# Issuing one gather of a mixture of experts later in GpSimd's queue

**Profile.** The page is one execution under the profiler, slowest core; times in us unless marked ns, Lnnn a source line. Parts: engine busy times, 40 slices in busy tenths (PEclk is TensorE's granted clock), DMA queues, the critical chain, the costliest instruction groups (busy, mean ns, idle before and its releaser), DMA issues. The chain is left out here.

```text
span 811.7 us, 11414 instructions
## 1 busy us (share of the span) xinstructions
PE 613.8 (76%) x3747; PEld 460.3 (57%) x3747; DVE 560.7 (69%) x1014; ACT 506.0 (62%) x1020; POOL 605.4 (75%) x428
## 2 busy tenths in 40 slices
PE   7859999799997999967868726999443861589842
PEld 5427667487674876756657515766333750457531
DVE  5488989899898998999989588232116569822210
ACT  2478999787987889978896485433113369122400
POOL 6069999989999899998989382778860035378875
PEclk9969999799998999989999955999785995589967
DMA  5065855647455575655552093533334004153332
GB/s 158 10 203 159 253 190 158 216 158 248 168 193 179 169 234 169 191 199 201 198 182 104 2 280 85 156 36 41 40 28 108 1 1 110 25 150 43 40 37 26
DMA packets 71131, 104.52 MB, mean 129 GB/s; under 512 B 15545, under 2 KB 49122, under 8 KB 71074
## 3 DMA queue, kind: packets, MB, share of 16 engines
q1 hardware_dynamic: 59122, 93.58, 36.4%
q0 software_dynamic: 11264, 8.66, 8.0%
q10 hardware_dynamic: 688, 1.57, 0.7%
HBM read 90.12 MB, written 13.63 MB: 128 GB/s over the span
## 5 line engine op out<-in xcount | busy, mean ns | idle before, releaser
L415 POOL TENSOR_TENSOR product<-state,c_all 128x1024 f32<-128x1024 f32 x128 | 301.6, 2393 | 18.3 <-DVE state L734 14.4
L946 PE MATMUL m_psum<-ident,product 128*128 128x128 f32 x1024 | 138.1, 281 | 10.7 <-DVE state L734 5.7
L946 PEld LDWEIGHTS m_psum<-ident,product 128*128 128x128 f32 x1024 | 118.5, 145 | 32.8 <-issue 14.9
L734 DVE TENSOR_TENSOR_SCAN state<-decay,carry,m_psum 128x1024 f32<-128x1024 f32 x56 | 129.5, 2336 | 6.8 <-issue 4.1
L734 DVE TENSOR_TENSOR_SCAN state<-decay,m_psum 128x1024 f32<-128x1024 f32 x56 | 125.9, 2276 | 8.7 <-PE m_psum L970 3.3
L526 ACT ACTIVATE drive_T<-dtu_T,b_T 128x128 f32<-128x128 f32 x416 | 130.0, 393 | 1.2 <-PE m_psum L970 1.1
L548 ACT ACTIVATE decay<-dt,decay_rate 128x1024 f32<-128x1024 f32 x112 | 126.6, 1142 | 5.7 <-DVE state L734 4.1
L1460 ACT ACTIVATE f_f_T<-f_psum,f_b_T 128x512 f32<-128x512 f32 x64 | 44.0, 687 | 134.8 <-PE f_psum L1719 134.8
L1401 POOL DMA_INDIRECT f_got<-f_table,f_tokens x64 | 65.4, 1021 | 56.8 <-DVE f_tokens L1570 40.7
L840 PE MATMUL m_psum<-xn_T,w_tap 128*128 128x512 f32 (+2 forms) x128 | 69.4, 656 | 16.9 <-DVE dt L679 15.2
L970 PE MATMUL m_psum<-ident,drive_T 128*128 128x128 f32 x544 | 72.6, 277 | 9.2 <-DVE state L734 8.9
(11 more groups left out here) (261 smaller groups left out, 1074.9 us busy)
## 6 DMA issues: line engine op xcount, KB each, us to landing
c_all<-cb_dram SPq DMA_DIRECT2D x128, 512.0 KB, 4.2
b_all<-cb_dram SPq DMA_DIRECT2D x16, 512.0 KB, 5.1
f_table<-f_rows SPq DMA_DIRECT2D x2, 2176.0 KB, 12.3
X<-in_L_attn_a_x SPq DMA_DIRECT2D x4, 512.0 KB, 7.3
f_w_raw<-in_L_ffn_fc2s SPq DMA_DIRECT2D x1, 2048.0 KB, 17.8
between<-f_f SPq DMA_DIRECT2D x1, 2048.0 KB, 9.4
X<-between SPq DMA_DIRECT2D x4, 512.0 KB, 6.0
out<-f_f SPq DMA_DIRECT2D x1, 2048.0 KB, 9.4
```

Source lines behind the costliest of these rows:

```text
L415: pool.tensor_tensor(product[:, n % RING, :], state[:, n % RING, :], c_all[:, n % RING, :], ALU.mult).then_inc(product_ready, 1)
L734: dve.tensor_tensor_scan(state[:, n % RING, :], flat(pair(n)) if alone else decay[:, n % RING, :], lone_drive[:, made(n, "lone") % LONES, ...
L946: last = pe.matmul(psum[:, Y + i // BT, i % BT * P:(i % BT + 1) * P], product[:, n % RING, i * P:(i + 1) * P], ident[:], start=(s == 0 and ...
```

**Old kernel.**

| what | value |
|---|---|
| median of three runs | 815.0 us |
| span of the profiled execution | 811.7 us |
| GpSimd (POOL) busy | 605.4 us, 75% |
| TensorE (PE) busy | 613.8 us, 76% |
| L1401 gathers | 64, 1,021 ns each on GpSimd's queue |
| L1411 scatter-adds, first and second mixture | 32 and 32, 1,570 and 1,574 ns each |
| mean granted TensorE clock | 0.875 |

**Task.**

```python
x = x + mamba(layernorm(x))
x = x + ffn(layernorm(x))
x = x + attention(layernorm(x))
x = x + ffn(layernorm(x))

# ffn
scores = (jnp.tanh(xf @ gate_w.T) + 1.0) * 0.5
vals, idx = jax.lax.top_k(scores.T, k)              # k = 512 rows for each of 8 experts
y = layernorm(xf[flat_idx].reshape(k, n, d))
h = gelu(jnp.einsum('knd,nfd->knf', y, fc1s) + b1s)
o = (jnp.einsum('knf,ndf->knd', h, fc2s) + b2s) * kept_w[:, :, None]
out = xf.at[flat_idx].add(o.reshape(k * n, d))
```

**Modification.** One number of the list moves: 19 gathers instead of 20 are issued ahead of expert 0's scatter-adds, the numbers ahead of the experts 1 to 5 stay (3, 3, 2, 2, 2), and one gather, the 32nd, is issued between the scatter-adds of the experts 5 and 6. So each gather from the 20th on takes the place of the one behind it. It applies to both mixtures.

```diff
     GROUPS = ((0, 1), (1, 2), (2, 4), (4, E))
-    SHARE = (20, 3, 3, 2, 2, 2, 0, 0)
+    SHARE = (19, 3, 3, 2, 2, 2, 1, 0)
     BY = room["BY"]
```

**Predicted.** The prediction took GpSimd's queue of gathers and scatter-adds to pace the stretch in both mixtures. It added delays of 8.8 us (first mixture) and 7.4 us (second, 1.25 us saving included) to 815.0, giving 831.2 us, range 828.0 to 834.5.

**After the run.** New time over old: 1.0201, so slower.

The kernel after takes 831.0 us (median of five runs, 829.98 to 832.47) where the kernel before takes 815.0 us (median of five, 813.35 to 817.38): a ratio of 1.0201, with a 95% interval of 1.0181 to 1.022, so it is slower, by about 2%. The profiled execution took 832.47 us, with a span of 830.7 us.

A forecast was written before the change was run, and what follows sets the result against it.

The forecast's parts named there:

- The engines' order makes expert 6 wait for expert 7's gather: TensorE turns expert 7's rows before expert 6's second layer, so expert 6's scatter-adds also wait for the last gather.
- The gather's start and landing: GpSimd's moved gather starts 0.30 us behind expert 5's scatter-adds; TensorE can start 2.61 us after the gather's start.
- The size per mixture: Delay before expert 6's scatter-adds, reaching the end: 8.8 us in the first mixture, 7.4 us in the second.
- Expert 7 was forecast to follow expert 6 with the same spacing: Expert 7 keeps its spacing behind expert 6; X reloads only when every scatter-add has landed, so both delays reach the end.
- No saving at the front of the first mixture, about 1.25 us in the second: Ahead of GpSimd's first scatter-add: first mixture waits for VectorE's rows, saving nothing; second waited only for issue, saving 1.25 us.
- the wait for expert 6's own last gather: That gather slips behind a group of scatter-adds too; TensorE's wait should fit before expert 5's turn.
- The way to the other side: Moved gather only fills the idle 2.48 us before expert 6, TensorE's wait off the path: 813.8 us; chance of faster 0.02.

**Why the prediction was right.**

The forecast was 831.2 us (828.0 to 834.5), slower, and the kernel took 831.0 us against 815.0 us. The main cause is the place of the last gather of expert 7, behind expert 5's scatter-adds: expert 6, which does not use it, waits for it, and GpSimd stood idle for 10.8 and 10.2 us before expert 6's scatter-adds in the two mixtures, against 2.6 and 2.5 us before. With the other 31 gathers where they were before, moving the last one alone there gave 830.8 us, against 813.7 us for the kernel before beside it. With 19 gathers first and the last one left ahead of expert 5's scatter-adds the kernel took 815.39 us, no measurable difference.

1. **The engines' order makes expert 6 wait for expert 7's gather: right.** TensorE turns expert 7's rows before expert 6's second layer. After the change, in the second mixture, the second layer's inputs were ready at 791.55 us and it began at 802.53 us, behind the turn at 801.62 us. The Trainium skill says in "TensorE: Matmul & The Clock Gate", section "The mechanism", that matmuls keep program order in start and end; by that rule a ready second layer can't pass the waiting turn, and the trace agrees. With expert 6's second layer put first on TensorE alone, and GpSimd's queue as in the kernel after, the time fell to 822.42 us, from 831.0 us.

2. **The forecast named TensorE alone, but VectorE holds expert 6 too: a link left out.** Its program scales expert 7's rows ahead of expert 6's bias. With only TensorE's order changed, the bias came right behind that scaling, at 799.67 us, although its second layer was done at 792.78 us, and GpSimd still idled 5.92 us before expert 6's scatter-adds. As TensorE's wait covers this one in the kernel after, the sum did not suffer.

3. **The gather's start and landing: right.** The moved gather was forecast to start 0.30 us behind expert 5's scatter-adds, and TensorE 2.61 us behind the gather's start. The trace shows 0.30 us and 2.69 us in the second mixture, 0.31 and 2.67 us in the first. By the fit in the Trainium skill's "DMA: Bandwidth & Descriptors", section "Anatomy of one DMA — SWDGE (gpsimd) path", 2.0 us plus the bytes at 436 GB/s, a gather of 128 rows of 544 bytes would take an estimated 2.2 us; the trace's figure is longer and is the one that counts.

4. **The size per mixture: a little small.** Forecast were 8.8 us and 7.4 us, the second with 1.25 us saved at its front. Measured from expert 5's first scatter-add to expert 7's, the first mixture lost 9.2 us, and the second 9.0 us less 1.1 us at its front, that is 7.9 us. The term that was mis-sized is expert 6's second layer, taken at the duration it had before: it went from 5.16 to 5.77 us in the first mixture and from 4.87 to 5.20 us in the second. In the stretch from the turn to its end the granted clock was 0.61 after and 0.68 before in the first mixture, 0.68 and 0.72 in the second. That the change made it slower is not shown: with 19 gathers first and the last one left in its place, these matmuls took 6.18 and 5.71 us. Expert 7 was forecast to follow expert 6 with the same spacing; it followed by 9.69 us instead of 9.98 us in the first mixture and by 9.62 instead of 9.69 us in the second. The medians (16.0 us apart, forecast 16.2) sit below the sum of these two profiles (17.1 us), by less than the spread of the runs, so the near hit of the total is partly luck.

5. **No saving at the front of the first mixture, about 1.25 us in the second: right.** GpSimd's idle time ahead of the first scatter-add grew from 2.33 to 3.62 us in the first mixture. In the second, the stretch from the first gather to expert 5's scatter-adds shrank by 1.1 us. The forecast that the wait for expert 6's own last gather, which also comes later, fits before expert 5's turn was right too: TensorE waited 8.32 and 9.23 us for it, and expert 5's scatter-adds still started 0.30 us behind the gather ahead of them.

6. **The way to the other side, the gather hidden in an idle gap with the waits off the path (813.8 us): did not happen.** The gather does fit the gap that the landing of scatter-adds leaves, but its reader does not keep up. With the order changed on both TensorE and VectorE, so that each finishes expert 6 before it takes expert 7's rows, expert 6's scatter-adds started with 1.19 us of idle time behind the gather, yet expert 7's waited 7.85 and 7.78 us, and the time was 822.97 us. So the loss has two layers. The order accounts for about half of it (831.0 to 822.97 us). The other half is expert 7's own chain behind the late gather, 4.8 and 5.3 us late in the two mixtures. The forecast had not priced that second layer.

**What to carry to other kernels.**

Before a load is issued later to fill a gap in a queue, look for its readers in each engine's program and for what stands behind them: a wait at the head of an in-order engine delays work that never touches the load. Then price the reader's own chain too, from the load to its last store. Here the gap was about 2.5 us, and the delay was 9 us with the waits in both programs and still about 5 us with the reader's chain alone. A gap is worth filling with a load only if what the load feeds has that much slack.

**What was unexpected.**

A gather between two groups of scatter-adds costs much less than its 0.95 to 1.02 us and the 0.30 us of issue, since each group waits for the one before it to land: GpSimd idled 2.57 us there with no gather between, and 1.24 us behind one gather. In the kernel before, one group of four followed the next by 9.69 us with no gather between in the second mixture (790.96 to 800.65), by 9.98 us in the first (592.54 to 602.52), and by 10.11 us with two (572.59 to 582.70); with one gather, in the kernel that moves the last gather alone, it was 9.80 us (572.66 to 582.46). A third costs about a full place: 11.34 us (540.96 to 552.30 in the kernel before). So GpSimd gains little by taking a first or second gather out of such a gap.

Work behind a wait of TensorE also ran slower. With both engines' orders changed, expert 7's eight first-layer matmuls took 5.18 us, shortly behind 5.57 us of idle TensorE, and the granted clock in them was 0.71. In the kernel before they took 3.60 us straight behind other matmuls, at a granted clock of 1.00. These 1.6 us lie in expert 7's own chain, so they are part of its 5.3 us in the second mixture. The mean granted clock of the whole execution tells nothing of it: it was 0.861 to 0.871 in the runs of the kernel after and 0.862 to 0.879 in sixteen runs of the kernel before.
